# State space: projecting each state by W_out first, then weighting the projection by C into x

### Which function is being tuned?

```python
xp = x @ W_in
x_gate, x_in = jnp.split(xp, 2, axis=-1)
x_in = jax.nn.silu(x_gate) * x_in
x_in = causal_depthwise_conv(x_in, conv_w) + conv_b      # 4 taps
delta = jax.nn.softplus(x @ W_delta + b_delta)
Bm = x @ W_B
Cm = x @ W_C
A = -jnp.exp(A_log)
def step(h, inputs):
    d_t, b_t, c_t, xt = inputs
    dA = jnp.exp(d_t[..., None] * A)
    h = dA * h + (d_t * xt)[..., None] * b_t[:, None, :]
    y_t = jnp.einsum('bn,bdn->bd', c_t, h)
    return (h, y_t)
...
y = jnp.swapaxes(ys, 0, 1) + D * x_in
return y @ W_out                                          # added to x
```

### Which lines change?

Each state is projected as it is, before the weighting: for each of four tiles of 128 tokens TensorE takes the state as the stationary operand and W_out as the moving one, so the result stands with time on partitions, in PSUM. There C of a token is one number for each partition, and VectorE adds the projection times C straight into x, four operations of 128 columns a step. The product with D (the skip) goes into a bank of its own and is added to x once a batch. C is projected with time on partitions; B is projected to 16 rows, written to DRAM and read back for each state by a DMA that repeats its row on all partitions, four steps ahead. The bf16 splitting, the spreading matmuls, ScalarE's copies of B and the transposes at a batch's end are gone, and so is the constant `m_state_rows`. The diff, cut:

```diff
-        bc_rest, bc_mid = sb("bc_rest", [P, S]), sb("bc_mid", [P, S], BF16)
-        bc = sb("bc", [P, 2, S], BF16)
+        b_rows = sb("b_rows", [DS, 2, S])
+        c_cols = sb("c_cols", [P, 2, TT, DS])
         b_all = sb("b_all", [P, AHEAD, S])
         inflow = sb("inflow", [P, AHEAD, HALVES, S])
-        state, seen = sb("state", [P, 3, HALVES, S]), sb("seen", [P, 2, HALVES, S])
-        outT = sb("outT", [P, S])
+        state = sb("state", [P, 3, HALVES, S])
+        b_kept = nc.dram_tensor("m_b_kept", (B, DS, S), F32, kind="Internal").ap()
         misc = ps("misc", [P, S])
-        p_b, p_c = ps("b", [P, S]), ps("c", [P, S])
-        p_out = ps("out", [P, S])
+        z = ps("z", [P, 2, S])
+        acc = ps("acc", [P, S])
         decay = ps("decay", [P, 2, HALVES, S])
 
...
-
-
-        PREPARE = [("xnT", 0), ("bc", 0), ("gate", 0), ("gate", 1), ("delta", 0), ("delta", 1), ("x", 0), ("x", 1),
-                   ("conv", 0), ("conv", 1)]
-        PE_SIDE = {0: [0], 1: [1], 2: [2], 3: [3], 4: [4], 5: [5], 6: [6], 7: [7], 8: [8], 10: [9]}
-        BACK_AT = 12
+        SKIP_AT, RESIDUAL_AT = 1, 4
+
+
+
+        PREPARE = [("xnT", 0), ("b", 0), ("c", 0), ("gate", 0), ("gate", 1), ("delta", 0), ("delta", 1), ("x", 0),
+                   ("x", 1), ("conv", 0), ("conv", 1)]
+        PE_SIDE = {0: [0], 1: [1, 2], 2: [3], 3: [4], 4: [5], 5: [6], 6: [7], 7: [8], 8: [9], 10: [10]}
         banks = [misc] + [decay[:, k, half, :] for k in range(2) for half in range(HALVES)]
         uses = [(job, half, 0) for job, half in PREPARE]
         for i in range(N_STEPS):
...
-                    "x": (xi_ready, HALVES * b + half + 1), "bc": (bc_sub, b + 1),
-                    "delta": (size_ready, HALVES * b + half + 1), "conv": (xc_ready, HALVES * b + half + 1),
-                    "back": (x_done, b + 1)}[job]
+                    "x": (xi_ready, HALVES * b + half + 1), "b": (b_copied, b + 1), "c": (c_ready, b + 1),
+                    "delta": (size_ready, HALVES * b + half + 1), "conv": (xc_ready, HALVES * b + half + 1)}[job]
...
         block = ctx.enter_context(nc.Block())
+
+        @block.sync
+        def _(sp):
+            for i in range(N_STEPS):
+                b, n = divmod(i, DS)
+                if n == 0:
+                    sp.wait_ge(b_copied, b + 1)
+                    sp.dma_start(b_kept[b], b_rows[:, b % 2, :]).then_inc(b_stored, 16)
+                    sp.wait_ge(b_stored, 16 * (b + 1))
+                if i >= AHEAD:
+                    sp.wait_ge(inflow_ready, i - AHEAD + 1)
+                sp.dma_start(b_all[:, i % AHEAD, :], b_kept[b, n:n + 1, :].broadcast_to([P, S])
+                             ).then_inc(b_in[i % AHEAD], 16)
 
         def normalise(eng, b):
...
-            def bc_rest_of(b):
-                dve.wait_ge(bc_hi, b + 1)
-                if b:
-                    dve.wait_ge(bc_ready, b)
-                rows = slice(0, 3 * QUAD)
-                nc.vector.tensor_tensor(bc_rest[rows, :], bank("bc", 0, b)[rows, :], bc[rows, b % 2, :],
-                                        ALU.subtract).then_inc(bc_sub, 1)
-
-            def bc_second(b):
-                dve.wait_ge(bc_sub, b + 1)
-                nc.vector.tensor_copy(bc_mid[0:3 * QUAD, :], bc_rest[0:3 * QUAD, :]).then_inc(bc_mid_ready, 1)
-                dve.wait_ge(bc_mid_ready, b + 1)
-                nc.vector.tensor_copy(bc[QUAD:2 * QUAD, b % 2, :], bc_mid[QUAD:2 * QUAD, :]).then_inc(bc_mid_put, 1)
-
-            def bc_third(b):
-                dve.wait_ge(bc_mid_put, b + 1)
-                nc.vector.tensor_tensor(bc[2 * QUAD:3 * QUAD, b % 2, :], bc_rest[2 * QUAD:3 * QUAD, :],
-                                        bc_mid[2 * QUAD:3 * QUAD, :], ALU.subtract).then_inc(bc_ready, 1)
-
             def rates(b):
...
             def residual(b):
-                full("back", 0, b)
+
+                dve.wait_ge(skip_psum, b + 1)
+                dve.wait_ge(added, TT * (DS * b + RESIDUAL_AT - 1))
                 xb = x_sb[:, b * TT:(b + 1) * TT, :]
-                nc.vector.tensor_tensor(xb, bank("back", 0, b).rearrange("p (n d) -> p n d", n=TT), xb,
+                nc.vector.tensor_tensor(xb, acc[:].rearrange("p (n d) -> p n d", n=TT), xb,
                                         ALU.add).then_inc(x_done, 1)
 
...
-            side = {3: [(bc_rest_of,)], 4: [(bc_second,)], 5: [(bc_third,)], 8: [(gated, 0)], 9: [(gated, 1)],
-                    11: [(rates,)]}
-
-            def see(i):
-
-                dve.wait_ge(state_ready, i + 1)
-                dve.wait_ge(c_psum, i + 1)
-                if i >= 2:
-
-                    dve.wait_ge(out_psum, (i - 2) // DS + 1 + i - 1)
-                nc.vector.tensor_tensor(seen[:, i % 2, :, :], state[:, i % 3, :, :],
-                                        p_c[:].rearrange("p (o t) -> p o t", o=1)
-                                        .broadcast_to([P, HALVES, S]), ALU.mult).then_inc(seen_ready, 1)
+            side = {8: [(gated, 0)], 9: [(gated, 1)], 11: [(rates,)]}
+
+            def add(i):
+
+                b, n = divmod(i, DS)
+                dve.wait_ge(z_psum, i + 1)
+                dve.wait_ge(c_ready, b + 1)
+                if n:
+                    dve.wait_ge(added, TT * i)
+                if n == RESIDUAL_AT - 1:
+                    dve.wait_ge(x_done, b + 1)
+                for t in range(TT):
+                    xt = x_sb[:, b * TT + t, :]
+                    nc.vector.scalar_tensor_tensor(out=xt, in0=z[:, i % 2, t * P:(t + 1) * P],
+                                                   scalar=c_cols[:, b % 2, t, n:n + 1], in1=xt,
+                                                   op0=ALU.mult, op1=ALU.add).then_inc(added, 1)
 
             for i in range(N_STEPS):
                 b, n = divmod(i, DS)
                 dve.wait_ge(inflow_ready, i + 1)
                 dve.wait_ge(decay_ready, i + 1)
                 if i >= 3:
-                    dve.wait_ge(seen_ready, i - 2)
+                    dve.wait_ge(z_psum, i - 2)
...
                         job(b + 1, *args)
-                if n == BACK_AT + 2 and b:
-                    residual(b - 1)
+                if n == RESIDUAL_AT:
+                    residual(b)
                 if i:
-                    see(i - 1)
-            see(N_STEPS - 1)
-            residual(B - 1)
+                    add(i - 1)
+            add(N_STEPS - 1)
...
-                pool.wait_ge(b_ready, i + 1)
+                pool.wait_ge(b_in[k], 16 * (i // AHEAD + 1))
                 if i >= AHEAD:
                     pool.wait_ge(state_ready, i - AHEAD + 1)
...
 
-            def bc_first(b):
-                full("bc", 0, b)
+            def b_out(b):
+
+                full("b", 0, b)
                 if b >= 2:
-                    act.wait_ge(c_psum, DS * (b - 1))
-                rows = slice(0, 3 * QUAD)
-                nc.scalar.copy(bc[rows, b % 2, :], bank("bc", 0, b)[rows, :]).then_inc(bc_hi, 1)
+                    act.wait_ge(b_stored, 16 * (b - 1))
+                nc.scalar.copy(b_rows[:, b % 2, :], bank("b", 0, b)[0:DS, :]).then_inc(b_copied, 1)
+
+            def c_out(b):
+
+                full("c", 0, b)
+                if b >= 2:
+                    act.wait_ge(added, TT * DS * (b - 1))
+                nc.scalar.copy(c_cols[:, b % 2, :, :], bank("c", 0, b)[:, 0:TT * DS]
+                               .rearrange("p (t n) -> p t n", t=TT)).then_inc(c_ready, 1)
 
...
 
-            def result(b):
-                act.wait_ge(out_psum, (b + 1) * (DS + 1))
-                if b:
-                    full("back", 0, b - 1)
-                nc.scalar.copy(outT[:], p_out[:]).then_inc(outT_ready, 1)
-
-            def copy_b(i):
-                act.wait_ge(b_psum, i + 1)
-                if i >= AHEAD:
-                    act.wait_ge(inflow_ready, i - AHEAD + 1)
-                nc.scalar.copy(b_all[:, i % AHEAD, :], p_b[:]).then_inc(b_ready, 1)
-
             tokens_turned(0)
             std_of(act, TT, NT)
-            bc_first(0)
+            b_out(0)
+            c_out(0)
             for half in range(HALVES):
                 gate_in(0, half)
...
                 convolved(0, half)
-            for i in range(COPY_LEAD):
-                copy_b(i)
-            side = {3: [(tokens_turned,)], 4: [(bc_first,)], 5: [(gate_in, 0)], 6: [(gate_in, 1), (gates,)],
+            side = {3: [(tokens_turned,)], 4: [(b_out,), (c_out,)], 5: [(gate_in, 0)], 6: [(gate_in, 1), (gates,)],
                     7: [(sizes, 0)], 8: [(sizes, 1)], 10: [(softs,)], 12: [(convolved, 0)], 14: [(convolved, 1)]}
             act.wait_ge(zeros_ready, 1)
...
-                if i + COPY_LEAD < N_STEPS:
-                    copy_b(i + COPY_LEAD)
-                if n == 2 and b:
-                    result(b - 1)
                 if b + 1 < B:
                     for job, *args in side.get(n, ()):
                         job(b + 1, *args)
-            result(B - 1)
 
         @block.tensor
...
```

(134 more changed lines are left out.)

### What does the profiler show before the change?

The page is one execution under the profiler, slowest core; times in us unless marked ns, Lnnn a source line. Parts: engine busy times, 40 slices in busy tenths (PEclk is TensorE's granted clock), DMA queues, the critical chain, the costliest instruction groups (busy, mean ns, idle before and its releaser), DMA issues. The chain is left out here.

```text
span 794.0 us, 11177 instructions
## 1 busy us (share of the span) xinstructions
PE 595.1 (75%) x3709; PEld 373.5 (47%) x3709; DVE 555.0 (70%) x901; ACT 386.4 (49%) x722; POOL 357.6 (45%) x251
## 2 busy tenths in 40 slices
PE   2369999999985298728779879879876555988881
PEld 0136556565634288723233333323332254877770
DVE  6486687777715644443899999999999766544443
ACT  2035666656663043317677677677555112433333
POOL 6223050320000167741856857746775002777771
PEclk9998999999996589968899999999999855999996
DMA  2713031130002511220000000000000070111125
GB/s 90 236 56 113 3 128 35 55 110 2 2 2 69 230 38 46 49 68 0 0 0 1 0 0 1 0 0 1 0 1 0 24 268 17 48 46 47 46 46 170
DMA packets 34525, 40.69 MB, mean 51 GB/s; under 512 B 3888, under 2 KB 29808, under 8 KB 34352
## 3 DMA queue, kind: packets, MB, share of 16 engines
q1 hardware_dynamic: 29632, 30.74, 11.6%
q0 software_dynamic: 4608, 9.19, 4.3%
q10 hardware_dynamic: 240, 0.20, 0.1%
HBM read 20.12 MB, written 7.21 MB: 34 GB/s over the span
## 5 line engine op out<-in xcount | busy, mean ns | idle before, releaser
L1323 POOL TENSOR_TENSOR m_inflow<-m_dx,m_b_all 128x1024 f32<-128x1024 f32 x64 | 152.7, 2400 | 58.6 <-ACT m_b_all L1402 54.3
L1288 DVE TENSOR_TENSOR_SCAN m_state<-m_decay,m_inflow 128x1024 f32<-128x1024 f32 x64 | 146.1, 2282 | 5.1 <-POOL m_inflow L1323 4.8
L987 POOL DMA_INDIRECT f_xs<-f_tokens,f_token x62 | 66.1, 1065 | 181.2 <-DVE f_token L868 162.9
L351 DVE TENSOR_REDUCE a_row_max<-a_mx 128x2 f32<-128x256 f32 (+3 forms) x128 | 102.2, 820 | 45.2 <-PE a_mx L636 44.8
L492 ACT ACTIVATE a_probs<-a_st 128x512 f32<-128x512 f32 x160 | 91.8, 596 | 70.0 <-PE a_st L608 67.8
L1542 PE MATMUL m_out<-m_seen,pack_later_f 128*128 128x512 f32 x256 | 123.5, 606 | 0.0
L1429 ACT ACTIVATE m_decay<-m_rate,m_a_neg 128x511 f32<-128x511 f32 x128 | 83.2, 685 | 21.2 <-DVE m_state L1288 20.8
L1001 POOL DMA_INDIRECT f_pair_y<-f_y,f_pair x62 | 69.5, 1120 | 30.7 <-ACT f_y L959 17.9
L898 DVE TENSOR_TENSOR f_hid<-f_sg,f_p_u 128x384 f32<-128x384 f32 x62 | 34.4, 554 | 69.0 <-PE f_p_u L1064 69.0
L634 PE MATMUL a_mx<-a_KA,a_QA 96*128 96x128 bf16 (+3 forms) x256 | 65.6, 310 | 16.9 <-DMA a_QA<-a_parts 12.4
L1277 DVE TENSOR_TENSOR m_seen<-m_state,m_c 128x1024 f32<-128x1024 f32 x64 | 76.9, 1202 | 0.7 <-PE m_c L1495 0.5
(11 more groups left out here) (209 smaller groups left out, 1054.6 us busy)
## 6 DMA issues: line engine op xcount, KB each, us to landing
f_w_all<-in_f_w SPq DMA_DIRECT2D x16, 576.0 KB, 7.6
a_QA<-a_parts SPq DMA_DIRECT2D x44, 128.0 KB
a_KA<-a_parts SPq DMA_DIRECT2D x44, 128.0 KB
f_back<-f_pair_y SPq DMA_DIRECT2D x12, 256.0 KB, 3.9
f_tokens<-f_xn SPq DMA_DIRECT2D x8, 256.0 KB, 2.3
pack_later_bf<-in_later_bf SPq DMA_DIRECT2D x1, 1056.0 KB, 7.7
x_sb<-in_x SPq DMA_DIRECT2D x4, 256.0 KB, 4.5
out<-x_sb SPq DMA_DIRECT2D x4, 256.0 KB, 2.4
```

Source lines behind the costliest of these rows:

```text
L351: nc.vector.reduce_max(row_max[:, q % 2, r, 2 * p:2 * p + 2], mx[:, m % 2, :, 0:P * (r + 1)], AX_X).then_inc(mx_read, 1)
L987: nc.gpsimd.indirect_dma_start(xs[:, s % RING, :], None, tokens, bass.IndirectOffsetOnAxis(ap=token[:, s:s + 1], axis=0)).then_inc(xs_in[s ...
L1288: nc.vector.tensor_tensor_scan(state[:, i % 3, :, :].rearrange("p h t -> p (h t)"), decay[:, i % 2, :, :].rearrange("p h t -> p (h t)"), i ...
L1323: nc.gpsimd.tensor_tensor(inflow[:, k, :, :], dx[:, b % 2, :, :], b_all[:, k, :] .rearrange("p (o t) -> p o t", o=1) .broadcast_to([P, HAL ...
```

### What were the times without the change?

| | us |
|---|---|
| median of 3 runs | 798.46 (794.91 to 798.66) |
| the profiled execution's own time, span of its trace | 795.78, 794.0 |
| busy: PE, DVE, ACT, POOL | 595.1, 555.0, 386.4, 357.6 |
| steps of the state space | from 376.3 (first inflow) to about 627 (last add into x) |
| between two scans in a quiet stretch (504.59 and 507.90) | 3.31 |
| a step there: scan, `see`, decay (two records), inflow | 2.28, 1.20, 1.30, 2.32 |
| TensorE in such a step: products with W_out (four records), spreading B and C | 1.88, 0.38 and 0.39 |

### What was expected?

The prediction took VectorE as the limit where the change acts; its terms, -17 + 0 + 6 - 3 = -14 us, gave 784.5. It predicted 785 us, 8 times in 10 between 774 and 797.

### Did it help?

Change in run time: -1.6%.

The kernel after takes 784.84 us (median of 4 runs, 783.99 to 786.44); the kernel before takes 798.56 us beside it. The ratio is 0.984, with an interval of 0.980 to 0.987: 13.7 us, or 1.6%, faster. The profiled execution took 783.99 us, its span is 782.2.

A forecast was written before the change was run, and what follows sets the result against it.

The forecast's parts named there:

- The main cause: VectorE's path: three-part splitting of B and C and waiting ahead of it go, 17.8 us less about 1 overlap, -17.
- A new step gives nothing, within 3 us: Scan loop: four 128-column multiply-adds, 1.1 us, replace one weighting adding 1.11; 0, within 3 us over 64 steps.
- Waits for TensorE of 6 us: Steps with side work, C's projection queued behind ScalarE: 2 us of VectorE stall on each of three batches, +6.
- The end, -3 us: Stage end: no transposing back; wait of 3.55 us and add of 0.69 become products, 2.2, with four adds; -3.
- The strongest way to the other side: Loop multiply-adds held up by GpSimd, half as long again: 0.55 us a step, costing 35 us, about 820 us.

### Why was the prediction right in sum, and in which steps it missed?

The forecast was 785 us, the median is 784.84. That it came so near is luck: errors of about 10 us to either side cancelled. The terms of the forecast were -17, 0, +6 and -3 us, with nothing for the preparation; the traces give -18.6, -7.6, +13.7, -3.8 and +2.1.

**The main cause.** The three-part bf16 splitting of B and C left VectorE's chain of scans. Leaving out the splitting alone in the kernel before, with no other part of the change, gave 781.8 us and a loop (first scan to last add into x) shorter by 15.0 us, where the whole change made it shorter by 16.1. Putting the same four operations back into the kernel after cost 10.6 us. The prediction gave this step 17 us; the rows that went are 15.0 us and the waiting ahead of them 3.6. The step was right in its mechanism and 1.6 us too small. It summed three of the four operations and left out the small copy:

```profile
L1227 DVE COPY m_bc<-m_bc_mid 32x512 bf16<-32x512 bf16 x3 | 0.8, 283 | 0.1
```

And it took off 1 us for overlap, which these rows do not have: from start to start the twelve of them take 15.1 us.

**A new step gives nothing, within 3 us: missed, by 6 us.** The prediction took four multiply-adds to cost VectorE 1.1 us a step, as much as the one weighting. Their records do last 1.10 us, but a scan starts 1.01 us after the adds start, and scans follow each other every 3.21 us in place of 3.31: 0.10 us over 63 steps, 6 us. The row used for the forecast, four in a row in 1.14 us, has the same overlap with its neighbour, of which 0.09 us had been taken off for the weighting and only 0.04 here. Beside it, the add that finishes the step sizes ran in 1.20 us where it had been 1.73, 1.6 us over three batches.

**Waits for TensorE of 6 us: missed, they were 13.7 us in the loop.** The trace has 14.9 us of waits for a product in 11 places, 1.2 of them at the end. The prediction named the steps with the skip product and the convolution, and the projection of C that waits in TensorE's queue for ScalarE. These places hold 9.1 us, 7.3 of them at the skip and C (where the wait for ScalarE is only 0.66 us a batch and the rest is TensorE's work) and 1.9 at the convolution. The places to which it gave no price hold 4.6 us: 3.0 at the second of the two projections for the step sizes (delta), where TensorE stands still for 1.86 us behind ScalarE's work on the gate, and 1.6 at the first products of the stage. The granted clock has a part in it that the prediction did not name: the first products of the stage took 3.78 us at 0.50 of the full clock, right behind 8.0 us in which TensorE did nothing, where later ones take 2.02, and those behind the first batch's second delta projection 3.26 in place of 1.95. With the projection of C moved away, the waits of 2.97, 2.14 and 2.14 us became 1.41, 0.51 and 0.51 and the time 780.5 us, so that product did stand in the way. The two waits of 0.55 us at the second delta projection grew to 2.0, with the stand-still unchanged at 1.86 us, by a granted clock of 0.5 in place of 1.0. With the skip product moved too they were 3.0 to 4.0 us, by a stand-still of 2.68 us and the low clock together. What the single bank between TensorE and ScalarE costs beyond the stand-stills is not shown: no kernel with a second bank ran.

**The end, -3 us: right.** From the end of the last scan to the last add into x it took 7.1 us before and 3.3 after, 3.8 less.

**Not forecast: 2.1 us lost before the first scan.** C's projection with time on partitions is a stage of its own between B and the gates. From the turned tokens being ready (the end of ScalarE's copy of them) to ScalarE's first copy of a gate it took 3.8 us before and 5.7 after, 1.9 of the 2.1. This is read from the traces; no run moved it.

The sum by the traces: -15.0 and -3.6 (splitting and its wait), -6 and -1.6 (step), +13.7 (waits), -3.8 (end), +2.1 (preparation) is -14.2 us. In the two traces the preparation and the loop together are 14.0 us shorter, and the measured medians differ by 13.7; the two single profiled spans differ by 11.8, with 2.0 us more ahead of the state space, where the change has no work.

**The strongest way to the other side did not come.** It was that the multiply-adds would be held up by GpSimd as the small casts had been, at 35 us. They ran at 1.10 us for four with GpSimd multiplying all the while. The operations that were held up read SBUF alone. The cast of 96x512 took 0.42 us in the preparation, with GpSimd idle, and 1.87 us (mean) in the loop; the last subtraction, with both inputs in SBUF, 0.68 and 2.16 us. The multiply-add takes its projection from PSUM and only x from SBUF, like the product of gate and projection (0.66 us in the loop, 0.69 in the preparation). The Trainium skill, "GPSIMD Engine Reference", section 1 (Specifications), says that GpSimd shares its SBUF interfaces with VectorE and contends with VectorE instructions in a two-port mode or with two SBUF inputs; the trace agrees for two SBUF inputs, with 0.68 against 2.16 us for the subtraction and no slowing of the multiply-add with its one SBUF tensor. The cast has one SBUF input, and the trace does not record in which mode it ran; its 0.42 against 1.87 us shows only that it was held up.

### What carries over to other kernels?

In a loop that one engine bounds, look first at the small jobs that stand between its big ones: of 15.0 us for the splitting, only 6.2 (three times 0.69, 0.42, 0.28 and 0.68 us) were the operations at their undisturbed length, the rest was being held while GpSimd worked. The simplest edit that takes them out, here the kernel before without the splitting, shows how much of a gain is theirs and how much is left for a large rewrite, even where, as here, that edit gives up the precision and is good for the measurement only. When an engine's product moves behind another engine's queue, list for each step what stands ahead of it there, with the waits of that other work, before putting a figure on the stall. And when a wait for TensorE grows after an edit, compare the length of its products and its granted clock at that place before calling the growth a queue: with C's projection moved, all of the growth was the clock.

### What did the runs show of the hardware?

In the places below, the hold-up between VectorE and GpSimd lasted about as long as the instruction of the one that came first, and it went both ways. In the kernel after with the splitting's work put back, a copy of 32x512 bf16, 0.28 us in the preparation of the kernel before, was held until GpSimd's multiply had ended:

```profile
405.58 2.39 POOL L1332 TENSOR_TENSOR m_inflow<-m_dx,m_b_all 128x1024 f32<-128x1024 f32 x1 [2.98 <-DVE m_state L1298]
405.78 2.33 DVE L1232 COPY m_bc<-m_bc_mid 32x512 bf16<-32x512 bf16 x1
```

It ended at 408.11, the multiply at 407.97. In the kernel after, VectorE's add of two SBUF tensors started first, and GpSimd's multiply took 3.19 us in place of the usual 2.35:

```profile
428.90 1.20 DVE L1223 TENSOR_TENSOR m_rate<-m_rate,m_soft 128x1024 f32<-128x1024 f32 x1
...
429.13 3.19 POOL L1310 TENSOR_TENSOR m_inflow<-m_dx,m_b_all 128x1024 f32<-128x1024 f32 x1 [1.60 <-DVE m_state L1276]
```

That is 0.84 us longer, near the 0.97 us that VectorE's add still had to run. Before the change GpSimd had started first, and that add took 1.73 us.

TensorE's granted clock went down to 1.2 GHz inside the loop, at places where the engine had just stood still, and not each time. Behind a stand-still of 1.86 us, the sixteen records of a state's products took 1.95 us at a granted clock of 1.00 in two batches of the kernel after, and 3.41 us at 0.53 in the kernel with C's projection moved.
